# The router of an expert layer moved into the attention stage ahead of it

### What does this kernel compute?

```python
x = _layernorm(x + _L0_attn_ref(x, ...))          # self attention, B = 8 batches of 256 tokens, D = 256
x = _layernorm(x + _L0_xattn_ref(x, ctx_1024, ...))  # cross attention, 16 heads of 64, 128 memory keys
x = _layernorm(x + _L0_ffn_ref(x, ...))           # first expert layer, below
x = _layernorm(x + _L1_attn_ref(x, ...))          # state space layer
x = _layernorm(x + _L1_xattn_ref(x, ...))         # linear attention
x = _layernorm(x + _L1_ffn_ref(x, ...))           # second expert layer

def _L0_ffn_ref(x, gamma, beta, Wr, br, W1, b1, W2, b2):   # E = 8 experts, F = 1024, K = 2
    xn = (x - mu) * jax.lax.rsqrt(var + LN_EPS) * gamma + beta
    probs = jax.nn.softmax(xn @ Wr + br, axis=-1)
    scores, idx = jax.lax.top_k(probs, K)
    full = relu(xn @ W1_e + b1_e) @ W2_e + b2_e            # for each expert e
    c = jnp.einsum('ef,efh->eh', jax.nn.relu(b1), W2) + b2
    output = jnp.sum(scores[..., None] * (full[idx] - c[idx] + c.sum(axis=0)), axis=2)
    return x + output
```

### What was edited?

The first expert layer's prologue is taken out of its block. In the attention stage, after a batch's output norm, VectorE computes the second norm of its two rows (statistics, then two passes over each row with gamma and beta), the sync engine's queue stores them to the table, TensorE transposes them (job `rT`) and multiplies them with the router's weights (job `rL`), and VectorE adds the bias into a tile `logits` that the expert layer reads. The jobs stand at units 27 and 30 of a batch's 32, one batch behind; the unit loop ends 14 units later than before (`UNITS + UX`, with `UX` = 32, for `UNITS + 18`). In the expert block the norm, the stores, the transposes and the router sums are gone, the clamp of the biases `b1_all` stands before the softmax's sum, and TensorE's fill-in matmuls (`occupy`) have other counts, places and 128 columns for 256. In the second expert layer all low parts of the weights are made on VectorE; before, the fourth of four chunks of every other tile was made on GpSimd.

```diff
+            put(v + 27, "rT", i - 1)
+            put(v + 30, "rL", i - 1)
...
-        FIRST, END = -24, UNITS + 18
+        FIRST, END = -24, UNITS + UX
...
+                        if kind == "rT":
+                            sp.wait_ge(first_ready, ND * b + ND)
+                            by_token = empty[0][1:B * S + 1, :].rearrange("(p t) d -> p t d", t=B * ND)
+                            sp.dma_start(by_token[:, ND * b:ND * b + ND, :], first_rows).then_inc(first_stored, 16)
...
+                    if r == 20 and 0 <= i - 1 < B:
+                        take_root("first", i - 1)
...
+                        nc.scalar.copy(first_T, by_kd(bank[:])).then_inc(rT_copied, 1)
...
+                    elif kind == "rL":
+                        nc.vector.tensor_tensor(logits[:, ND * b:ND * b + ND, :], bank[:, 0:ND * E].rearrange("p (t e) -> p t e", t=ND),
+                                                first_br.unsqueeze(1).to_broadcast([128, ND, E]), ALU.add).then_inc(rL_added, 1)
...
+                    nc.vector.scalar_tensor_tensor(first_rows[:, s, :], x[:, ND * b + s, :], mv["first"][:, s, 0:1], first_gb[:, 0, :], ALU.subtract, ALU.mult).then_inc(first_gained, 1)
...
+                    nc.vector.scalar_tensor_tensor(first_rows[:, s, :], first_rows[:, s, :], root["first"][:, s:s + 1], first_gb[:, 1, :], ALU.mult, ALU.add).then_inc(first_ready, 1)
...
+                        if r == 19:
+                            dve.wait_ge(ln_done["xo"], i + 1)
+                            norm_stats("first", i)
+                        if r == 20:
+                            norm_aggr("first", i)
+                        if r in (22, 23):
+                            gained_row(i, r - 22)
+                        if r in (24, 25):
+                            whole_row(i, r - 24)
...
+                    elif kind == "rT":
+                        pe.wait_ge(first_ready, ND * b + ND)
+                        last = transposed(bank, first_rows)
+                    elif kind == "rL":
+                        pe.wait_ge(rT_copied, b + 1)
+                        for s in range(ND):
+                            for k in range(KD):
+                                last = nc.tensor.matmul(bank[:, s * E:s * E + E], first_T[:, k, tok(s)], first_wr[:, k, :], start=(k == 0), stop=(k == KD - 1))
...
-    on_dve = lambda n, c: c < 3 or n % 2 == 0 if FT == 4 else c % 2 == 0
+    on_dve = lambda n, c: shared or c % 2 == 0
...
-            if ln_rows is not None:
-                pool.wait_ge(s_rows[1], 16)
-                for t in range(TT):
-                    pool.wait_ge(s_scaled, t + 1)
-                    nc.gpsimd.tensor_tensor(xn_of(t), xn_of(t), bcast[:, 1, :], ALU.add).then_inc(s_xn, 1)
...
-                        nc.vector.scalar_tensor_tensor(xn_of(t), x[:, t, :], mv[:, t, 0:1], bcast[:, 0, :], ALU.subtract, ALU.mult).then_inc(s_centred, 1)
...
             def probabilities():
-                if shared:
-                    dve.wait_ge(s_gconst, GCONST)
+                dve.wait_ge(s_gconst, GCONST)
+                if b_down is not None:
+                    dve.wait_ge(s_ctb, 32)
+                    nc.vector.tensor_scalar(b1_all[:], b1_all[:], 0.0, None, ALU.max).then_inc(s_ctp, 1)
...
-                    nc.tensor.matmul(ps[5][:, 0:D], ident[:], bcast[:, 1, :], start=True, stop=True)
-
-            if not shared:
-                pe.wait_ge(s_rows[1], 16)
-                occupy(4)
-            for t in range(TT if not shared else 0):
...
-                last.then_inc(s_tr, 1)
-                if t >= 1:
-                    router_logits(t - 1)
...
+                    nc.tensor.matmul(ps[5][:, 0:128], ident[:], ident[:], start=True, stop=True)
...
             if not shared:
-                constant(0)
-                occupy(12)
                 count_slots()
-                for e in range(1, 4):
+                for e in range(0, 4):
                     constant(e)
-                occupy(6)
+                occupy(8)
                 constant(4)
-                occupy(8)
+                occupy(10)
                 numbers_of_slots()
                 for e in range(5, E):
                     constant(e)
-                occupy(4)
                 pe.wait_ge(s_from, 1)
...
                 transposes(0)
+                occupy(3)
```

More of the change, by code:

```diff
@@ L8 @@
+import math
 import concourse.bass as bass
@@ L20, with attention_layers @@
 DT_MIN, DT_MAX = 0.001, 0.1
[L23 removed]
+def attention_layers(nc, sems, x_in, ctx_in, x, empty, logits, w):
     fp32, fp32r = mybir.dt.float32, mybir.dt.float32r
@@ L33, in attention_layers @@
     KEYS = S + MEM
+    E = logits.shape[2]
     KX = KEYS // 128
@@ L85, in attention_layers @@
         sq = scratch[:, 0:ND * 2 * D].rearrange("p (t n) -> p t n", t=ND)
+        after_wox = lambda at, *shape: scratch[:, ND * 2 * D + at:ND * 2 * D + at + math.prod(shape)]
+        first_gb = after_wox(0, 2, D).rearrange("p (n d) -> p n d", n=2)
+        first_rows = after_wox(2 * D, ND, D).rearrange("p (t d) -> p t d", t=ND)
+        first_T = after_wox(4 * D, KD, S).rearrange("p (k s) -> p k s", k=KD)
+        first_wr = after_wox(4 * D + KD * S, KD, E).rearrange("p (k e) -> p k e", k=KD)
+        first_br = after_wox(4 * D + KD * S + KD * E, E)
         vself = scratch[:, ND * 2 * D:].rearrange("p (b t d) -> p b t d", b=V_BUFS, t=ND)
@@ L106, in attention_layers @@
         rms_root = sb("rms_root", [128, ND * 8])
-        st = {n: sb(f"st_{n}", [128, ND, 6]) for n in ("x", "x1", "xo")}
-        mv = {n: sb(f"mv_{n}", [128, ND, 2]) for n in ("x", "x1", "xo")}
-        root = {n: sb(f"root_{n}", [128, ND]) for n in ("x", "x1", "xo")}
+        st = {n: sb(f"st_{n}", [128, ND, 6]) for n in ("x", "x1", "xo", "first")}
+        mv = {n: sb(f"mv_{n}", [128, ND, 2]) for n in ("x", "x1", "xo", "first")}
+        root = {n: sb(f"root_{n}", [128, ND]) for n in ("x", "x1", "xo", "first")}
         nmax = sb("nmax", [128, RING])
@@ L250, in wait_drained @@
                 eng.wait_ge(xo_sum, b + 1)
+            elif kind == "rT":
+                eng.wait_ge(rT_copied, b + 1)
+            elif kind == "rL":
+                eng.wait_ge(rL_added, b + 1)
             elif kind[0] == "k":
@@ L321, in _ @@
                             sp.dma_start(staged["wox"], w["wox"]).then_inc(w_loaded["wox"], 16)
+                        if (kind, b) == ("k5", 1):
+                            sp.wait_ge(w_low, SPLIT_DONE["wox"])
+                            for dst, src in ((first_gb[:, 0, :], w["g0"].partition_broadcast(128)), (first_gb[:, 1, :], w["b0"].partition_broadcast(128)),
+                                             (first_br, w["br0"].partition_broadcast(128)), (first_wr, w["wr0"].rearrange("(k p) e -> p k e", p=128))):
+                                sp.dma_start(dst, src).then_inc(first_loaded, 16)
+                        if kind == "rT":
+                            sp.wait_ge(first_ready, ND * b + ND)
+                            by_token = empty[0][1:B * S + 1, :].rearrange("(p t) d -> p t d", t=B * ND)
+                            sp.dma_start(by_token[:, ND * b:ND * b + ND, :], first_rows).then_inc(first_stored, 16)
                         if (kind, b) in MOVE:
@@ L330, in _ @@
                 sp.wait_ge(s_filled, 16 * len(empty))
+                sp.wait_ge(first_stored, 16 * B)
             @block.gpsimd
@@ L421, in drain @@
                         nc.scalar.copy(xT[0][:], by_kd(bank[:])).then_inc(high, 1)
+                    elif kind == "rT":
+                        if b >= 1:
+                            act.wait_ge(job_raw, NUMBER["rL", b - 1] + 1)
+                        nc.scalar.copy(first_T, by_kd(bank[:])).then_inc(rT_copied, 1)
                     else:
@@ L464, in _ @@
                     for kind, b in DONE_AT.get(v, []):
-                        if kind[0] != "o" and kind[0:2] not in ("v0", "v1"):
+                        if kind[0] != "o" and kind[0:2] not in ("v0", "v1", "rL"):
                             drain(kind, b)
@@ L528, in normalise, with gained_row, whole_row @@
                     last.then_inc(ln_done[name], 1)
+                def gained_row(b, s):
+                    if s == 0:
+                        dve.wait_ge(ln_var["first"], b + 1)
+                        if b >= 1:
+                            dve.wait_ge(first_stored, 16 * b)
+                            dve.wait_ge(job_raw, NUMBER["rT", b - 1] + 1)
+                        else:
+                            dve.wait_ge(w_low, SPLIT_DONE["wox"])
+                            dve.wait_ge(first_loaded, 64)
+                    nc.vector.scalar_tensor_tensor(first_rows[:, s, :], x[:, ND * b + s, :], mv["first"][:, s, 0:1], first_gb[:, 0, :], ALU.subtract, ALU.mult).then_inc(first_gained, 1)
+                def whole_row(b, s):
+                    dve.wait_ge(ln_root["first"], b + 1)
+                    dve.wait_ge(first_gained, ND * b + s + 1)
```

(75 more changed lines are left out.)

19 lines of the change are left out of this document (8 added, 11 removed).

### What does the profiler show before the change?

The page is one execution under the profiler, slowest core; times in us unless marked ns, Lnnn a source line. Parts: engine busy times, 40 slices in busy tenths (PEclk is TensorE's granted clock), DMA queues, the critical chain, the costliest instruction groups (busy, mean ns, idle before and its releaser), DMA issues.

```text
span 1498.5 us, 28207 instructions
## 1 busy us (share of the span) xinstructions
PE 1379.6 (92%) x9216; PEld 1153.0 (77%) x9216; DVE 1091.9 (73%) x2399; ACT 936.2 (62%) x2314; POOL 840.3 (56%) x887
## 2 busy tenths in 40 slices
PE   4898999999999999969999999868899998998997
PEld 4666788888888888766999999635566656998896
DVE  4797766676666766657788884499898994867833
ACT  4787665565655655542788881167788773467753
POOL 3684454444444444442788873259787884066753
PEclk9999999999999999958999999989999999999999
DMA  4212453443534534246566658654353431237675
GB/s 154 66 35 49 115 143 96 109 121 98 128 96 96 141 92 108 51 149 242 202 228 226 215 205 272 262 177 149 131 174 120 142 113 56 85 106 246 213 246 196
DMA packets 96018, 219.30 MB, mean 146 GB/s; under 512 B 21434, under 2 KB 49028, under 8 KB 88068
## 3 DMA queue, kind: packets, MB, share of 16 engines
q1 hardware_dynamic: 88388, 197.05, 42.0%
q0 software_dynamic: 7488, 20.46, 4.2%
HBM read 149.28 MB, written 16.78 MB: 111 GB/s over the span
## 4 chain that ended last, share of the span: by engine, by line
PE 31%; POOL 7%; DVE 6%; issue 6%; ACT 3%; DMA 3%; SPq 0%; POOLq 0%; DVEq 0%; ACTq 0%
PE m_ps L1865 9%; PE m_ps L1842 9%; POOL s_hc L2182 5%; PE m_ps L1839 2%; PE m_ps L1860 2%; DMA arrived<-in_down 2%; DVE s_h L2551 2%; PE s_yps L2619 1%; PE m_ps L1822 1%; DVE m_hs L1616 1%; PE s_yps L2727 1%; PE m_ps L1910 1%; PE m_ps L1733 1%; PE m_ps L1740 1%; ACT s_dps L2261 1%
## 5 line engine op out<-in xcount | busy, mean ns | idle before, releaser
L344 POOL TENSOR_TENSOR a_pexp<-a_pexp,a_rsum 128x384 f32<-128x384 f32 (+1 forms) x320 | 245.6, 786 | 271.3 <-DVE a_rsum L557 271.0
L433 ACT ACTIVATE a_pexp<-a_ps,a_nmax 128x384 f32<-128x384 f32 (+1 forms) x320 | 181.3, 566 | 154.8 <-DVE a_nmax L553 154.0
L553 DVE TENSOR_REDUCE a_nmax<-a_ps 128x1 f32<-128x384 f32 (+1 forms) x320 | 153.5, 521 | 51.1 <-PE a_ps L653 42.7
L2182 POOL TENSOR_TENSOR s_hc<-s_h,s_bc_rows 128x1024 f32<-128x1024 f32 x64 | 151.0, 2363 | 52.6 <-DVE s_h L2551 51.4
L1865 PE MATMUL m_ps<-m_w2s,m_hs 128*128 128x256 f32 x1032 | 153.0, 284 | 6.0 <-DVE m_hs L1616 5.3
L1842 PE MATMUL m_ps<-m_xT,m_w1s 128*128 128x256 f32 x1032 | 153.7, 285 | 2.4 <-DVE m_xT L1573 2.2
L1161 POOL DMA_INDIRECT m_xrow<-table,m_row_from x78 | 82.7, 1061 | 121.6 <-DVE m_row_from L1515 88.7
L2551 DVE TENSOR_TENSOR_SCAN s_h<-s_dps,s_inp 128x512 f32<-128x512 f32 x128 | 148.9, 1206 | 0.0
L676 PE MATMUL a_ps<-a_ident,a_pexp 128*128 128x128 f32 x896 | 143.6, 273 | 3.6 <-ACT a_pT L270 2.8
L1865 PEld LDWEIGHTS m_ps<-m_w2s,m_hs 128*128 128x128 f32 x1032 | 135.5, 191 | 7.5 <-ACT m_yrow L1304 3.6
L1842 PEld LDWEIGHTS m_ps<-m_xT,m_w1s 128*128 128x128 f32 x1032 | 135.5, 191 | 3.3 <-DVE m_xT L1573 2.7
(11 more groups left out here) (461 smaller groups left out, 3528.8 us busy)
## 6 DMA issues: line engine op xcount, KB each, us to landing
s_bc_rows<-s_bc_table SPq DMA_DIRECT2D x64, 512.0 KB, 3.7
arrived<-in_down SPq DMA_DIRECT2D x29, 1024.0 KB
arrived<-in_up SPq DMA_DIRECT2D x23, 1024.0 KB
a_q_stack<-a_moved_a SPq DMA_DIRECT2D x128, 128.0 KB
a_q_stack<-a_moved_b SPq DMA_DIRECT2D x128, 128.0 KB, 2.4
a_k_stack<-a_moved_a SPq DMA_DIRECT2D x128, 64.0 KB
a_k_stack<-a_moved_b SPq DMA_DIRECT2D x128, 64.0 KB, 2.0
m_w<-in_up SPq DMA_DIRECT2D x16, 512.0 KB
```

The lines of the kernel that those rows point to most:

```text
L344: nc.gpsimd.tensor_tensor(pexp[:, r, 0:n], pexp[:, r, 0:n], rsum[:, r:r + 1].to_broadcast([128, n]), ALU.mult).then_inc(normed, 1)
L433: nc.scalar.activation(pexp[:, r, 0:n], ps_s[score_bank(u)][:, 0:n], ACT.Exp, bias=nmax[:, r:r + 1], accum_out=sums[:, r:r + 1]).then_inc( ...
L553: nc.vector.tensor_reduce(nmax[:, u % RING:u % RING + 1], ps_s[score_bank(u)][:, 0:keys_of(u)], AX.X, ALU.max, negate=True).then_inc(maxed, 1)
L2182: nc.gpsimd.tensor_tensor(halves(hc[:, u % HC_RING, :]), halves(h[:, u % H_RING, :]), bc_rows[:, u % BC_RING, 1, :].unsqueeze(1).to_broadc ...
```

### How long did it take before?

| | before |
|---|---|
| time, median of 3 runs (lowest to highest) | 1501.82 us (1498.96 to 1502.19) |
| the profiled execution: time, span | 1500.26 us, 1498.5 us |
| PE busy | 1379.6 us (92%) |
| VectorE (DVE) busy | 1091.9 us (73%) |
| ScalarE (ACT) busy | 936.2 us (62%) |
| GpSimd (POOL) busy | 840.3 us (56%) |
| mean granted TensorE clock | 0.968 |
| attention stage, expert block's first instruction | 0 to 643.4 us, 643.49 us |

### Faster or slower?

About level: a run takes 0.44% more time than it did.

| | before | after |
|---|---|---|
| time, median of 19 runs each (lowest to highest) | 1500.88 us (1496.01 to 1505.88) | 1507.31 us (1502.79 to 1512.77) |
| ratio to before, 95% interval | | 1.0044 (1.0032 to 1.0057) |
| the profiled execution: time, span | 1500.26 us, 1498.5 us | 1509.21 us, 1507.4 us |
| PE, DVE, ACT, POOL busy | 1379.6, 1091.9, 936.2, 840.3 us | 1367.9, 1097.7, 925.0, 824.7 us |
| mean granted TensorE clock | 0.968 | 0.966 |

The kernel is slower by 0.44%, 6.4 us between the medians. This is the page of the profile of after: the span, TensorE's busy time, and its busy tenths and granted clock in 40 slices.

A forecast was written before the change was run, and what follows sets the result against it. It took TensorE to bound the cross attention and a serial chain the expert block's head; -27 + 7.5 + 12 = -7.5 us gave 1494.5 us, between 1487.5 and 1502 us.

The forecast's parts named there:

- The price within the attention: Cross attention, the seven batches other than the last: 10 us on TensorE and 2 us on VectorE, together +12 us.
- expert block's start to its first tile: Head of the expert block: 28.6 us before the softmax go, 3.5 return, 2 more go at the counts; -27 us.
- last batch's norm and router, behind the attention: End of the attention: the last batch's norm and router have nothing to hide them; +7.5 us.
- TensorE's transposes and sums, by themselves: Cross attention, seven batches: four transposes and eight records of sums, about 1.4 us a batch at full clock; +10 us.
- VectorE's passes, by themselves: Cross attention, the seven batches other than the last: VectorE's added passes cost +2 us.
- 2 us for VectorE's added passes: Cross attention, the seven batches other than the last: what VectorE's added passes add to the time, +2 us.
- a stall of TensorE by these passes: Cross attention, slower case: VectorE's added passes stall TensorE for some 10 us; chance of a slower kernel 0.14.
- router matmuls that don't speed up with the clock: Cross attention, slower case: the router's matmuls stay at their pace, 16 us; chance of a slower kernel 0.14.
- first tiles at half clock: Expert block, slower case: first tiles run at half clock after longer idling, 4 us; chance of a slower kernel 0.14.
- the load of the biases: Head of the expert block: VectorE waits for it until 4.5 us in, starting the choice of experts some 3.5 us later.
- The idle time before the counts: Head of the expert block: VectorE's 2.53 us idle for the slot counts, behind TensorE's fill-in matmuls, shrink by about 2.
- The second expert layer's low parts: Second expert layer: making all the weights' low parts on VectorE was taken to cost zero.

### Why was the prediction wrong?

The prediction set a gain at the head of the expert block against a price in the attention, and came to 7.5 us faster. The kernel is 6.4 us slower. The gain at the head came out nearly as forecast, and so did the work of the last batch, which stands behind the attention. The price within the attention, 12 us in the prediction, was 24.6 us.

The measured column is read from one trace of each kernel; "by themselves" is a kernel with only that share of the work in the attention. From the first batch's addition of the cross attention's output to the last one's it took 404.3 us before and 429.0 after, 412.3 with VectorE's share alone, and 415.1 with TensorE's alone.

| term | predicted | measured |
|---|---|---|
| expert block's start to its first tile | -27 us | -25.9 us |
| last batch's norm and router, behind the attention | +7.5 us | +7.6 us |
| TensorE's transposes and sums, by themselves | +10 us | +10.7 us |
| VectorE's passes, by themselves | +2 us | +7.9 us |
| both together, beyond the sum of the two | 0 | +6.0 us |
| second expert layer | 0 | not resolved (ratio 0.9998) |
| sum | -7.5 us | +6.3 us |

**The main cause.** In the cross attention VectorE takes the maxima of the scores, ScalarE the exponential from them, and TensorE goes on to its next scores. VectorE's work for the second norm stands, in its own order, ahead of these maxima. At one place in each batch they come 1.5 us later than before; with the second norm left out they come when they did. The exponential follows, and TensorE, busy 98% of that stage before, stands idle at its next scores (0.66 us) and again for the normed rows before it can transpose them (0.58 us). With the second norm's work 14 units later, in a stretch where VectorE has gaps, and the transposes and sums moved along with it, a steady batch took 61.30 us, for 63.36 after the change and 59.97 before it; both waits were gone, and the 1.33 us that were left are TensorE's added work (1.32 us of busy time). That kernel took 0.9931 of the time of before, instead of 1.0044. It is the place of the passes and not their amount.

**The step that failed** is the term "2 us for VectorE's added passes", together with their effect on TensorE's new work, for which the sum has no term. No row stands behind the 2 us: the prediction's own figure for the statistics and four passes of a batch is 2.4 us, some 17 us for seven batches, and it took nearly all of that as hidden on an engine that is busy 67 of 100 us. With TensorE's new work taken away, VectorE's share alone still cost 7.9 us. With both there, 24.6 - 10.7 = 13.9 us stand where 2 were forecast, since 10.7 is what TensorE's work costs alone. With the transposes and sums two units later, so that TensorE no longer waits for the rows, 5.6 us of the 24.6 went. The prediction did name a stall of TensorE by these passes, at some 10 us, as one of three things that together would make the kernel slower. The other two were router matmuls that don't speed up with the clock, which didn't come true, and first tiles at half clock, which didn't either (the first tile's twelve matmuls took 1.71 us before and after, at a granted clock of 1.00); the stall, at its measured size, was enough by itself.

**The transposes and sums on TensorE** were sized rightly: about 1.4 us a batch at the full clock was forecast and 1.37 measured, with the second norm taken out. That the sums speed up with the clock held: a record took 0.16 us before, at a granted clock of 0.50, and with a batch's eight records issued a second time each added 0.09 us at 1.00.

**The end of the attention** was right: 7.5 us forecast, 7.6 found, between the last batch's output norm and the expert block. The statistics, two pairs of passes at 0.88 us each with the root on GpSimd between them, the transposes, a copy and the sums follow one another there with nothing beside them.

**The head of the block** came out right, -27 us forecast and -25.9 measured, but partly by luck: two errors cancel. The slot counts came 28.3 us sooner after the block's start, more than the 27 of the whole term. The prediction had VectorE wait for the load of the biases until 4.5 us into the block. Their clamp stood 2.7 us in, and in the profile it wasn't a load that released it but the last of GpSimd's constants (it ended at 679.68 us, the clamp began at 679.72), for which the new order makes VectorE wait as well. The idle time before the counts shrank by 1.2 us (2.53 to 1.33), not by 2. Then 2.4 us were given back behind the counts. In the chain that leads to the first tile two loads of down weights for the constant term stand for 7.8 and 13.0 us, where they stood for 4.8 and 12.9 before. TensorE's sums of that term now begin behind the counts, and the prediction's sum ended at the counts; that this order costs the 2.4 us is read from the chain and wasn't tried.

**The second expert layer's low parts** were taken as zero. The kernel before with that edit alone took 0.9998 (0.9981 to 1.0016) of its time: nothing that can be resolved.

### What carries over to other kernels?

That an engine is busy only two thirds of the time doesn't make new work on it free: ask at which place in its order the new work will stand, and who waits for the instruction right behind it. Where another engine is full, as TensorE here, such a delay is lost once for every repetition of the stage, and the same work a few units further on can be free: the same passes cost 1.14 us a batch by themselves at one place and nothing that shows at another. The Trainium skill, page "Perfetto Trace Analysis", section "Optimizing Scalar/DVE Operations", says that where ScalarE or VectorE isn't saturated but causes bubbles on other engines, breaking up its instructions may let work finish sooner. The bubbles were there, 0.66 and 0.58 us a batch; moving the instructions removed them, and breaking them up was not tried.

### What did the runs show of the hardware that was not expected?

A pass over a row on VectorE took 0.48 us or up to 0.89 us, and longer where GpSimd was at work. In the timeline of after, the four passes of a batch (VectorE, L573 and L578), GpSimd's normalisation of the exponentials beside them, the maxima (L603), exponential and scores (L712) of that stretch, and TensorE's transposes (L695) that waited for the last pass:

```profile
388.17 0.83 POOL L369 TENSOR_TENSOR a_pexp<-a_pexp,a_rsum 128x384 f32<-128x384 f32 x1
...
388.67 0.61 DVE L573 SCALAR_TENSOR_TENSOR a_scratch<-tokens,a_mv_first,a_scratch 128x256 f32<-128x256 f32 x1
...
389.43 1.61 POOL L369 TENSOR_TENSOR a_pexp<-a_pexp,a_rsum 128x384 f32<-128x384 f32 x2 [0.43 <-DVE a_rsum L607]
...
390.44 0.89 DVE L573 SCALAR_TENSOR_TENSOR a_scratch<-tokens,a_mv_first,a_scratch 128x256 f32<-128x256 f32 x1
...
391.25 1.01 DVE L603 TENSOR_REDUCE a_nmax<-a_ps 128x1 f32<-128x384 f32 x2
...
391.83 0.58 ACT L464 ACTIVATE a_pexp<-a_ps,a_nmax 128x384 f32<-128x384 f32 x1 [2.02 <-DVE a_nmax L603]
...
392.64 0.94 PE L712 MATMUL a_ps<-a_k_stack,a_q_stack 128*128 128x384 f32 x4 [0.66 <-DMA a_k_stack<-a_moved_b]
...
393.30 0.48 DVE L578 SCALAR_TENSOR_TENSOR a_scratch<-a_scratch,a_root_first 128x256 f32<-128x256 f32 x1
...
393.93 1.79 POOL L369 TENSOR_TENSOR a_pexp<-a_pexp,a_rsum 128x384 f32<-128x384 f32 x2 [2.89 <-DVE a_rsum L607]
...
394.22 0.82 DVE L578 SCALAR_TENSOR_TENSOR a_scratch<-a_scratch,a_root_first 128x256 f32<-128x256 f32 x1
...
395.19 0.63 PE L695 MATMUL a_ps<-a_ident,a_scratch 128*128 128x128 f32 x4 [0.58 <-DVE a_scratch L578]
```

The pass at 393.30 us has GpSimd idle beside it and takes 0.48 us; the one at 394.22 lies wholly within GpSimd's work and takes 0.82, and those at 388.67 and 390.44, which it overlaps in part, 0.61 and 0.89. GpSimd's pair of instructions took 1.79 us around the pass at 394.22 and 1.61 where a pass overlapped only its end, as without any pass (1.61 in the kernel before). The same four lengths come back, within 0.02 us, in every steady batch looked at. Four passes at 0.48 us would be 1.92 us; they took 2.80, so an estimate of this contention is 0.88 us a batch. The overlap alone doesn't fix the length: where the passes stood 14 units later, one that lay wholly within four of GpSimd's instructions (409.20 us) took 0.51 us and another (410.59) 0.87. How much of the wait for the maxima the contention makes was not tried apart from the passes. The Trainium skill, page "SBUF — State Buffer", section "Who interferes with whom", says that a VectorE instruction with two inputs in SBUF contends with a GpSimd instruction that reads SBUF, and that the order of issue decides which of the two waits; both inputs of these passes are tiles in SBUF, and the trace agrees in the main, by 0.82 against 0.48 us, but the pass of 0.51 us shows that not every overlap costs.

The profile puts TensorE's wait of 0.66 us before the scores at 392.64 us down to a transfer into the keys' tile. With TensorE's share left out, the wait of the same length at the same place is put down to the exponential. From the start of the maxima to the start of these scores it is 1.39 us in both (391.25 to 392.64, and 387.26 to 388.65), and again 1.39 (390.09 to 391.48) with the transposes and sums two units later. So the exponential is the likelier releaser; no kernel tried it by itself.
